# Pairwise bilinear kernel: one buffer for the transposed parts of x, nine tiles of x in the ring, and six units of W loaded packed in place of four

**Profiler page.** One profiled execution on the slowest core, in us unless ns is written; L12 is line 12 of the kernel. 1 busy time (PEld: TensorE's weight loads), 2 busy tenths in 40 slices (PEclk: granted clock), 3 DMA queues, 4 the chain that ended last, 5 costly groups with the idle time before them and its releaser, 6 DMA issues.

```text
span 246.2 us, 3929 instructions
## 1 busy us (share of the span) xinstructions
PE 211.1 (86%) x1310; PEld 171.3 (70%) x1334; DVE 166.7 (68%) x329; ACT 144.5 (59%) x238; POOL 184.8 (75%) x164
## 2 busy tenths in 40 slices
PE   7899799999999999999896988999699999983000
PEld 2567688888888888888685876878588888862000
DVE  5887977878787878787575746777467777685000
ACT  4698777676767676767475572757547675531000
POOL 7013999999999999999979695898939998566000
PEclk9999999999999999999999997999989999999555
DMA  6999996999999999999999999999999999999960
GB/s 227 330 329 383 374 332 284 410 371 408 414 422 421 452 403 437 412 428 425 425 418 420 431 404 444 407 424 421 435 414 441 415 431 423 432 423 434 416 261 41
DMA packets 15192, 96.12 MB, mean 390 GB/s; under 512 B 2117, under 2 KB 3141, under 8 KB 11589
## 3 DMA queue, kind: packets, MB, share of 16 engines
q1 hardware_dynamic: 14901, 95.57, 94.9%
q10 hardware_dynamic: 272, 0.31, 0.4%
HBM read 10.61 MB, written 85.20 MB: 389 GB/s over the span
## 4 chain that ended last, share of the span: by engine, by line
PE 40%; DMA 32%; POOL 8%; ACT 4%; issue 4%; DVE 3%; POOLq 1%; SPq 1%; DVEq 0%
DMA out_dram<-out_sb 29%; PE slot L531 18%; PE slot L523 14%; POOL out_sb L279 7%; PE turned L515 7%; ACT t_sb L351 2%; DVE out_sb L439 2%; DMA b_sb<-in_L_rec_b_dram 2%; DMA bias_rows<-b_parts 1%; POOL x_parts L269 1%; ACT W_stack L323 1%; PE slot L561 1%; POOLq L126 1%; SPq L218 1%; DVE W_stack L424 0%
## 5 line engine op out<-in xcount | busy, mean ns | idle before, releaser
L439 DVE TENSOR_TENSOR out_sb<-slot,x_sb 128x544 f32<-128x544 f32 (+18 forms) x306 | 151.7, 554 | 55.5 <-PE slot L531 41.5
L531 PE MATMUL slot<-W_stack,x_stack 128*128 128x512 f32 (+15 forms) x560 | 143.0, 367 | 0.0
L279 POOL TENSOR_TENSOR out_sb<-t_sb,x_sb 128x768 f32<-128x768 f32 (+3 forms) x94 | 120.0, 1298 | 27.8 <-ACT t_sb L351 27.1
L523 PE MATMUL slot<-bias_rows,ones 128*128 128x512 bf16 (+1 forms) x312 | 106.2, 387 | 10.6 <-DVE out_sb L439 9.4
L531 PEld LDWEIGHTS slot<-W_stack,x_stack 128*128 128x128 f32 x560 | 99.0, 195 | 12.4
L515 PE MATMUL turned<-ident_r,x_parts 128*128 128x128 f32 x400 | 101.9, 325 | 1.0 <-DVE x_parts L419 0.7
L343 ACT ACTIVATE x_stack<-turned 128x512 fp32r<-128x512 f32 (+1 forms) x112 | 60.6, 552 | 47.7 <-PE turned L515 47.6
L515 PEld LDWEIGHTS turned<-ident_r,x_parts 128*128 128x128 f32 x400 | 76.3, 197 | 3.1 <-issue 1.1
L269 POOL TENSOR_TENSOR x_parts<-x_sb,x_parts 128x448 fp32r<-128x448 f32 (+2 forms) x60 | 62.7, 1058 | 12.1 <-ACT x_parts L335 11.8
L351 ACT ACTIVATE t_sb<-slot 128x1024 f32<-128x1024 f32 x47 | 48.3, 1027 | 24.9 <-PE slot L531 23.2
L523 PEld LDWEIGHTS slot<-bias_rows,ones 128*128 128x128 bf16 x336 | 31.3, 97 | 31.2 <-DVE out_sb L439 11.6
(11 more groups left out here) (19 smaller groups left out, 10.9 us busy)
## 6 DMA issues: line engine op xcount, KB each, us to landing
out_dram<-out_sb SPq DMA_DIRECT2D x12, 2816.0 KB, 17.2
out_dram<-out_sb SPq DMA_DIRECT2D x13, 1504.0 KB, 17.8
out_dram<-out_sb SPq DMA_DIRECT2D x13, 880.0 KB, 19.5
x_sb<-in_r_x_dram SPq DMA_DIRECT2D x16, 416.0 KB, 8.6
out_dram<-out_sb SPq DMA_DIRECT2D x3, 1280.0 KB, 8.6
out_dram<-out_sb SPq DMA_DIRECT2D x3, 720.0 KB, 6.7
out_sb<-in_L_rec_W_dram SPq DMA_DIRECT2D x4, 512.0 KB, 6.4
out_dram<-out_sb SPq DMA_DIRECT2D x3, 576.0 KB, 8.4
```

What stands on the lines that cost most here:

```text
L279: last = nc.gpsimd.tensor_tensor(out_sb[t % 2][:, a:a + w], t_sb[n % 2][:, at:at + w], x_sb[t % RING][:, i + 1:F, :].rearrange("p f d -> p ...
L439: last = nc.vector.tensor_tensor(out_sb[t % 2][:, a:a + w], slot[use_of(t, u) % SLOTS][:, at:at + w], x_sb[t % RING][:, i + 1:F, :].rearra ...
L523: nc.tensor.matmul(slot[use_of(t, u) % SLOTS][:, lo:hi], ones[:, n // 3, :], bias_rows[:, at:at + hi - lo], start=True, stop=False)
L531: done = nc.tensor.matmul(slot[use_of(t, u) % SLOTS][:, a:z], x_stack[t % 2][:, place[i] * P:(place[i] + 1) * P], W_stack[:, unit_at[u] + ...
```

**Timings so far.**

- time, median of 3: 248.07 us (247.98 to 248.07)
- profiled execution: 248.0 us, span 246.2 us
- busy: PE, DVE, ACT, POOL: 211.1, 166.7, 144.5, 184.8 us
- DMA, mean over the span: 96.12 MB, 390 GB/s
- chain that ended last: PE 40%, DMA 32%, POOL 8%, ACT 4%, issue 4%, DVE 3%

**Reference program.**

```python
_I, _J = np.triu_indices(26, k=1)
v_i = x[:, i_idx, :]
v_j = x[:, j_idx, :]
t = jnp.einsum('bpd,ped->bpe', v_i, W) + b[None, :, :]
return t * v_j          # (2048, 325, 32) fp32, 85.2 MB
```

**Patch.** Units 8 and 9 join units 4 to 7 as packed units: one more packed load of 256 KB takes the place of two loads of W of 512 KB, with two more groups of four spreading matmuls on TensorE and their two copies on ScalarE in tile 0, and one split of 512 columns in place of two of 1,024 on ScalarE and on VectorE. x_stack becomes a single buffer. `pick` gets a tensor of its own, and the packed parts of W lie in x_parts. The ring of x has nine tiles: tiles 4 to 8 are loaded between the stores of tile 0 (before: tiles 4 and 5), and after the stores of tile t, tile t + 9 is loaded (before: t + 6).

```diff
--- before.py
+++ after.py
@@ -14,7 +14,7 @@
          ((3, 15), VEC), ((2, 16), VEC), ((1, 17), GPS), ((0, 18), VEC), (tuple(range(19, F - 1)), VEC)]
 
 
-SPREAD = (4, 5, 6, 7)
+SPREAD = (4, 5, 6, 7, 8, 9)
 
 GROUP = 3 * BANK
 GROUPS = -(-COLS // GROUP)
@@ -54,9 +54,9 @@
     TILES = x.shape[0] // P
     PARTS = P // D
     NU = len(UNITS)
-    SLOTS, T_BANKS, RING = 3, 2, 6
-
-    AHEAD, AFTER = 4, 7
+    SLOTS, T_BANKS, RING = 3, 2, 9
+
+    AHEAD, AFTER = 4, {7: (4, 5), 12: (6,), 16: (7, 8)}
 
     unit_cols = [sum(width(i) for i in fields) for fields, _ in UNITS]
     unit_at = [sum(unit_cols[:u]) for u in range(NU)]
@@ -67,7 +67,7 @@
     FIRST_GPS = (4, 8)
 
     USES = [("unit", 0), ("parts", 4), ("parts", 5), ("unit", 1), ("unit", 2), ("unit", 3), ("parts", 6), ("parts", 7),
-            ("unit", 4), ("unit", 5), ("unit", 6), ("unit", 7), ("unit", 8), ("unit", 9), ("unit", 10)]
+            ("unit", 4), ("unit", 5), ("parts", 8), ("unit", 6), ("parts", 9), ("unit", 7), ("unit", 8), ("unit", 9), ("unit", 10)]
 
 
     TURNS = [(8, 10, 7, 11), (9, 6, 12, 5), (13, 4, 14, 3), (15, 2, 16, 1), (17, 0, 18, 19), (20, 21, 22, 23), (24,)]
@@ -87,7 +87,8 @@
     PACKED = len(SPREAD) * 2 * BANK // 4
     PACKS = PACKED // BANK
     RAW_AT = unit_at[SPREAD[0]]
-    HIGH_AT, LOW_AT = 0, PACKED
+    HIGH, LOW = 0, 1
+    PACK_AT = [(1, 20, 0), (1, 12, 16), (0, 5, 9)]
 
 
     STORES = [(5, 4, 15), (9, 0, 4), (10, 15, F - 1)]
@@ -132,7 +133,7 @@
 
         x_sb = [sb(f"x_sb{n}", [P, F, D], fp32) for n in range(RING)]
         x_parts = [sb(f"x_parts{h}", [P, F - 1, PARTS, D], fp32r) for h in range(2)]
-        x_stack = [sb(f"x_stack{h}", [P, (F - 1) * P], fp32r) for h in range(2)]
+        x_stack = sb("x_stack", [P, (F - 1) * P], fp32r)
         W_stack = sb("W_stack", [P, COLS], fp32r)
         bias_rows = sb("bias_rows", [P, GROUP], bf16)
         out_sb = [sb(f"out_sb{h}", [P, COLS], fp32) for h in range(2)]
@@ -140,6 +141,8 @@
         ones = sb("ones", [P, GROUPS, P], bf16)
         ident = sb("ident", [P, P], fp32)
         ident_r = sb("ident_r", [P, P], fp32r)
+
+        pick = sb("pick", [P, PARTS, 6, D], fp32r)
         b_sb = sb("b_sb", [B_ROWS, B_COLS], fp32)
         b_rest = sb("b_rest", [B_ROWS, B_COLS], fp32)
         b_parts = sb("b_parts", [B_ROWS, 3, B_COLS], bf16)
@@ -148,8 +151,6 @@
         turned = [ctx.enter_context(nc.psum_tensor(f"turned{s}", [P, BANK], fp32)) for s in range(T_BANKS)]
 
         W_raw = out_sb[1]
-
-        pick = x_stack[0][:, (F - 7) * P:].rearrange("p (c q d) -> p c q d", c=PARTS, q=6)
 
         x_in = [sem(f"x_in{n}") for n in range(RING)]
         w_in = [sem(f"w_in{k}") for k in range(NW)]
@@ -193,8 +194,10 @@
         def raw(j):
             return W_raw[:, RAW_AT + j * BANK:RAW_AT + (j + 1) * BANK]
 
-        def pack(at, j):
-            return x_stack[1][:, at + j * BANK:at + (j + 1) * BANK]
+        def pack(part, j):
+
+            half, at = PACK_AT[j][0], PACK_AT[j][1 + part]
+            return x_parts[half][:, at:at + BANK // P, :, :].rearrange("p f r d -> p (f r d)")
 
         def load_pack(eng, j):
             eng.dma_start(raw(j), W_packed[:, j * BANK:(j + 1) * BANK]).then_inc(pack_in[j], 16)
@@ -218,14 +221,14 @@
                 sp.dma_start(bias_rows[part:part + 3 * GROUPS - 2:3, :], b_parts[:, part, :]).then_inc(bias_in, 16)
             load_pack(sp, 1)
             load_x(sp, 1)
-            for k in range(5, NW):
-                load_w(sp, k)
+            load_pack(sp, 2)
+            load_w(sp, 5)
             for t in range(2, AHEAD):
                 load_x(sp, t)
             for t in range(TILES):
                 for n, (u, lo, hi) in enumerate(stores_of(t)):
-                    if t == 0 and n == AFTER:
-                        for k in range(AHEAD, RING):
+                    if t == 0:
+                        for k in AFTER.get(n, ()):
                             load_x(sp, k)
                     a, z = first_col(lo), first_col(hi)
 
@@ -315,7 +318,7 @@
 
             def pack_high(j):
                 act.wait_ge(pack_in[j], 16)
-                nc.scalar.activation(pack(HIGH_AT, j), raw(j), ACT.Copy).then_inc(pack_high_done, 1)
+                nc.scalar.activation(pack(HIGH, j), raw(j), ACT.Copy).then_inc(pack_high_done, 1)
 
             def parts(u):
 
@@ -340,7 +343,7 @@
                 n = len(TURNS[c]) * P
                 at = place[TURNS[c][0]] * P
                 act.wait_ge(x_turned, t * NT + c + 1)
-                nc.scalar.activation(x_stack[t % 2][:, at:at + n], turned[(t * NT + c) % T_BANKS][:, 0:n],
+                nc.scalar.activation(x_stack[:, at:at + n], turned[(t * NT + c) % T_BANKS][:, 0:n],
                                      ACT.Copy).then_inc(x_stacked, 1)
 
             def copy(t, u):
@@ -368,16 +371,17 @@
             x_high(0, 3)
             x_empty(0, 3)
             x_high(1, 0)
-            w_high(5)
+            pack_high(2)
             parts(6)
             x_high(1, 1)
             parts(7)
             copy(0, 4)
             x_empty(0, 4)
-            w_high(6)
             x_empty(0, 5)
             x_high(1, 2)
-            w_high(7)
+            parts(8)
+            w_high(5)
+            parts(9)
             x_empty(0, 6)
             x_high(1, 3)
             copy(0, 8)
@@ -426,7 +430,7 @@
 
             def pack_low(j):
                 dve.wait_ge(pack_high_done, j + 1)
-                nc.vector.tensor_tensor(pack(LOW_AT, j), raw(j), pack(HIGH_AT, j).bitcast(fp32), ALU.subtract
+                nc.vector.tensor_tensor(pack(LOW, j), raw(j), pack(HIGH, j).bitcast(fp32), ALU.subtract
                                         ).then_inc(pack_low_done, 1)
 
             def multiply(t, u):
@@ -466,12 +470,11 @@
             multiply(0, 2)
             x_low(3)
             multiply(0, 3)
-            w_low(5)
+            pack_low(2)
             multiply(0, 5)
-            w_low(6)
             multiply(0, 6)
             multiply(0, 7)
-            w_low(7)
+            w_low(5)
             multiply(0, 9)
             multiply(0, 10)
 
@@ -529,7 +532,7 @@
                     a, z = max(a0, lo), min(a0 + width(i), hi)
                     if a < z:
                         done = nc.tensor.matmul(slot[use_of(t, u) % SLOTS][:, a:z],
-                                                x_stack[t % 2][:, place[i] * P:(place[i] + 1) * P],
+                                                x_stack[:, place[i] * P:(place[i] + 1) * P],
                                                 W_stack[:, unit_at[u] + a:unit_at[u] + z], start=False, stop=z == hi)
                 return done
 
@@ -560,7 +563,7 @@
                         q = (2, 0)[part]
                         done = nc.tensor.matmul(slot[n % SLOTS][:, h * BANK:(h + 1) * BANK],
                                                 pick[:, (2 * k + h) % PARTS, q:q + 4, :].rearrange("p r d -> p (r d)"),
-                                                pack((HIGH_AT, LOW_AT)[part], j), start=part == 0, stop=part == 1)
+                                                pack(part, j), start=part == 0, stop=part == 1)
                 done.then_inc(parts_out, 1)
 
             def halves(u):
```

**Outcome.** New time over old: 0.9905, so faster.

| | before | changed |
|---|---|---|
| time, median | 248.07 us (247.98 to 248.36) | 245.69 us (245.58 to 246.18) |
| profiled execution, span | 248.0 us, 246.2 us | 246.18 us, 244.4 us |
| busy: PE, DVE, ACT, POOL | 211.1, 166.7, 144.5, 184.8 us | 211.1, 164.6, 145.4, 183.6 us |
| DMA | 96.12 MB, 390 GB/s | 95.34 MB, 390 GB/s |

The changed kernel takes 0.9905 of the time before (95% interval 0.9889 to 0.992), 2.4 us less.

What follows compares the result with a forecast made beforehand. DMA, full from about 40 us on, was taken to set the end; -3.0 us for the moved loads and +1.0 us for a later tile 1 gave -2.0 us, so 246.1 us, range 244.8 to 247.8.

Steps and rivals of the forecast that it cites:

- What bounds the kernel: From about 40 us on the DMA engines are full (share 1.02, 425 GB/s), so DMA sets the end.
- The moved loads: Between the stores of tiles 0 and 1: three x tiles brought forward take 3.0 us of transfers off the end, -3.0 us.
- the second room: Ahead of the hole at 36.00 to 39.50 us: 0.79 MB less of W makes another 1.9 us for x tiles.
- Tile 1 later: Eight spreading matmuls, less idle time, bring TensorE to tile 1 0.7 us later; ScalarE adds 0.3 us: +1.0 us.
- The price of a late tile 1: At the start of tile 1: TensorE's and ScalarE's delay counts in full at the end, +1.0 us.
- The prediction's way to a slower kernel: In tile 0, extra PSUM slots and ScalarE copies serialize; tile 1 starts 4 us later: 249.1 us; slower 0.08.
- The single x_stack: In PE's order, the next tile's field groups are turned after products reading their place, so one buffer costs nothing.

**Why the prediction was mostly right, and where its steps missed.**

**The main cause.** The kernel is faster because its ring of nine tiles brings three loads of x forward into a hole of the DMA engines between the stores of tile 0 and those of tile 1. The kernel before with that ring alone, moving the same 96.12 MB, took 0.9911 of its time (0.9884 to 0.9938), 2.2 us less; the changed kernel took 0.9905, 2.4 us less (245.69 us against 248.07). With the packed W alone the time was 0.9987 (0.9955 to 1.0019), which can't be told from no change. With the ring alone, 0.81 MB more had been moved after 45 us than before, 1.9 us at 423 GB/s, and from 45 to 230 us the rate was 423 GB/s beside 422; so the gain comes from the first 45 us, and the deeper ring did little later on.

**What bounds the kernel: right.** The prediction said that DMA sets the end, since its engines are full from about 40 us on. In eight traces (the two kernels, the changed one a second time, and five variants) the bytes left to move at 45 us, at 423 GB/s, account for the span within 0.5 us. The Trainium skill (Perfetto Trace Analysis, section Roofline) puts the sixteen DMA engines of one core at about 435 GB/s together. The traces agree: 424 GB/s in the changed kernel from 45 us to 230 us.

**The moved loads, forecast as -3.0 us: right in kind, too large.** Three tiles of x were to fill both the hole and the room that fewer bytes of W would leave ahead of it. The hole did close: the DMA share at 36 to 39.5 us went from 0.45 to 0.98. The step that failed is the second room. W's bytes are gone from the early part of tile 0, at 17 to 21 us, where the share fell from 1.02 to 0.59, and at 27 to 30 us, where it fell from 0.96 to 0.81: about 2 us of new idle time. SyncE issues in order; two of the loads of x stood at 20.9 us as before, and the three added ones only behind the twelfth store of tile 0 or later, at 28 to 36 us, too late for the earliest gap. So the ring gave 2.2 us, and the 0.79 MB less of W 0.3 us (its interval runs from 1.1 us gained to 0.5 us lost). With the same loads moved a few stores forward the median was 244.75 us against 245.96 for the changed kernel beside it, in the direction that this reading wants, though the intervals overlap.

**Tile 1 later, forecast as +1.0 us: wrong, it came sooner.** The prediction charged the two new groups of spreading matmuls to TensorE, less the idle time that they fill, and some more work to ScalarE. The groups cost 0.93 and 0.94 us of TensorE's time from start to start (the 1.09 us that the prediction took for each is busy time, and the next group starts before it is over), the waits of 1.13 and 0.32 us went, and TensorE turned tile 1 only 0.1 us later: VectorE no longer splits the two units of W, and there is no wait for it to free a slot of PSUM. But the path was wrong too. What releases the first store of tile 1 is GpSimd, which finished sooner (below), and that store was issued at 37.49 us instead of 38.19, 23.3 us after tile 0's first store instead of 24.1. The packed W is what does it: with it alone the distance was 23.3 us as well, and with the ring alone or the single x_stack alone 24.0.

**The price of a late tile 1: right.** The prediction let a delay of TensorE count in full. With the new spreading matmuls done twice, 1.9 us more work, tile 1's first store came 25.2 us after tile 0's instead of 23.3, and the time was 0.9979 of before (0.9959 to 0.9999) instead of 0.9905, so about 1.8 us of the gain were lost. The prediction's way to a slower kernel, extra slots and copies that hold tile 1 back by 4 us, did not come about; at this price it would have taken the whole gain.

**The single x_stack, forecast as free: not settled.** Alone it took 1.0037 of the time before (1.0007 to 1.0067), 0.9 us more, but its profiled execution, at 247.60 us and the shortest of its runs, shows no new wait that would explain a loss. It gives nothing that could be owed to it in the ring's 2.2 us.

**The sum.** -3.0 + 1.0 = -2.0 us came close to the measured -2.4 partly by luck: the gain was too large, and the loss charged against it did not exist; the forecast of 246.1 us (244.8 to 247.8) stood 0.4 us above the measured 245.69.

**What to carry to other kernels.**

Where DMA is full for most of a kernel, look for the last idle moment of its engines and count the bytes that are left behind it: a change is worth what it takes off that number, whether by fewer bytes, by loads brought forward, or by stores made ready sooner. Bytes saved ahead of that moment save time only if something else is in the queue to take their place (here 0.79 MB gave 0.3 us, which can't be told from nothing), and in a queue that one engine fills in order this depends on where the other loads stand. Work added to an engine that feeds the first stores was free here up to its idle time there (two groups of 0.9 us made TensorE 0.1 us late), and after that cost about its full length.

**What the runs showed of the hardware that was not expected.**

**GpSimd slows beside VectorE's two-source operations in SBUF.** Timelines of POOL and DVE (start, busy us, engine, line, operation), kernel before, then changed:

```profile
22.72 3.58 POOL L279 TENSOR_TENSOR out_sb<-t_sb,x_sb 128x640 f32<-128x640 f32 x2 [4.36 <-ACT t_sb L351]
...
24.21 1.22 DVE L424 TENSOR_TENSOR W_stack<-out_sb,W_stack 64x1024 fp32r<-64x1024 f32 x1
```

```profile
22.78 2.55 POOL L282 TENSOR_TENSOR out_sb<-t_sb,x_sb 128x640 f32<-128x640 f32 x2 [4.35 <-ACT t_sb L354]
```

The same two multiplications took 1.03 us less once a 1.22 us split of W on VectorE no longer ran beside them; with the ring alone, where the split is still there, they took 3.58 us, and with the packed W alone 2.55 us. In the changed kernel the split of the last unit of W (1.25 us, from 27.98 us) reaches into GpSimd's next pair (128x768, from 28.73 us), which took 2.89 us; before, that pair began after the split and took 2.52. The Trainium skill (SBUF — State Buffer, section "Who interferes with whom") says that a `tensor_tensor` of VectorE with both inputs in SBUF contends with GpSimd's reads; the traces agree.

**A late bias load was followed by a stretch of half clock.** In two profiled executions (of the kernel with the packed W alone, and of the changed kernel with its loads of x issued sooner) the first stores were issued at 16.5 and 16.7 us instead of about 14. Why the bias rows landed late there is open. PE of the execution with the loads sooner, then its window (columns as above):

```profile
11.86 0.78 PE L526 MATMUL slot<-bias_rows,ones 128*128 128x512 bf16 x2 [2.28 <-DMA bias_rows<-b_parts]
12.11 2.24 PE L564 MATMUL slot<-x_parts,pick 128*128 128x512 f32 x4
```

```profile
12.00:16.00 4.00, 4.00 (x12) 3.15 (x11) 0.57 (x1) 1.61 (x2) 0.00 (x0) 0.57 0.90 325
```

TensorE sat idle for 2.28 us before its first bias matmul (2.21 us in the other late execution; 0.56 to 1.1 us in the six others, whose clock stayed at 1.00), and then its granted clock was 0.57 of the full 2.4 GHz over 4 us, mostly the lower level of 1.2 GHz; four spreading matmuls took 2.24 us (1.28 us in the changed kernel's trace). The late landing and the slow clock together put the first store some 2.7 us later. Since this lies ahead of the full stretch, the end moved too: 247.79 us against 244.6 to 244.9 in the other runs of that kernel.
